# One chunk fewer with the plain down product, and GpSimd's work of the first sequence in another order

### What does this kernel compute?

```python
xn = layernorm(x)                       # x: (32, 2048, 1024) f32
q, k, v = xn @ wq.T, xn @ wk.T, xn @ wv.T        # 16 heads of 64
y = ((q @ k.T) * D) @ v                 # D: causal, gamma[head] ** distance
y = groupnorm_per_head(y) * gn_w + gn_b # statistics over time and head
h = silu(xn @ wg.T) * (xn @ wu.T)       # 3072 hidden, int weights / 127
out = x + y @ wo.T + h @ wd.T
```

### What was edited?

- The plain form is used in chunks 0 and 1 only. Blocks 6 and 7, which were combined behind chunk 2, are loaded into ring slots twice in chunk 1: the extra loads ("e") come ahead of the weights of rows 8 and 16, and are combined at rows 2 to 4 and 13 to 15.
- In chunk 2 the sums of tokens begin at row 10 (`LATE_SUMS`).
- In the first sequence, GpSimd's state comes ahead of the cast and the stagings of a unit; at most 17 stagings are issued before unit 14 and 18 before the end of the units, the rest after the last state.
- The first halves of the attention weights are staged in chunks 2 and 3 (`STAGE_A`), not behind chunks 1 and 2. The second halves are cast by DMA straight into `sums` near the end of chunk 3, and stored to DRAM from there.

```diff
-NCL = 3
+NCL = 2
-COMBINED = ((0, 2, 4), (1, 3, 5), (6, 7))
-N_AT = {q: n for n, q in enumerate((0, 2, 4, 1, 3, 5, 6, 7))}
+COMBINED = ((0, 2, 4), (1, 3, 5))
+EXTRA = {4: 6, 8: 7}
+EXTRA_AT = {2: 6, 13: 7}
+N_AT = {q: n for n, q in enumerate((0, 2, 4, 6, 7, 1, 3, 5))}
+LATE_SUMS = {10: (0,), 11: (1,), 12: (2,), 13: (3,), 14: (4,), 15: (5,), 16: (6, 12), 17: (7,), 18: (13,),
+             19: (8,), 20: (14, 9), 21: (15,), 22: (10,), 23: (11,)}
+STAGE_A = {2: ((17, 0), (19, 1), (21, 2)), 3: ((17, 3), (19, 4), (21, 5))}
...
             for w in range(NW):
+                if f == 1 and w in EXTRA:
+                    out.append(("e", f, EXTRA[w]))
                 out.append(("gu", f, w))
...
+                if loads[i] == ("gu", 4, 0):
+                    for k in range(3):
+                        e.wait_ge(s_cast[k], 32)
+                        e.dma_start(out=dram["s_a"][3 + k], in_=sums[:, 4096 * k:4096 * (k + 1)]).then_inc(a_st, 16)
...
+            def cast_in(j):
+
+                part, kind = divmod(j - 6, 3)
+                o = 4096 * kind + 2048 * part
+                e.dma_start(out=sums[:, o:o + 2048].rearrange("p (a n) -> p a n", a=2),
+                            in_=dram["wa"][j].rearrange("p (a n) -> p a n", a=2)).then_inc(s_cast[kind], 16)
...
+                    if u > 0:
+                        state(s, 2 * u - 2)
+                    if s == 0 and u < 3:
+                        cast(3 * u + 3)
                     if s == 0 and u >= 2:
 
-                        while 14 * staged < 20 * (u - 1):
+                        while 14 * staged < 20 * (u - 1) and staged < (17 if u < 14 else 18):
                             stage(staged)
                             staged += 1
-                    if s == 0 and u < 3:
-                        cast(3 * u + 3)
-                    if u > 0:
-                        state(s, 2 * u - 2)
...
+                while s == 0 and staged < NW + 8:
+                    stage(staged)
+                    staged += 1
...
+                    for fm, j in STAGE_A.get(f, ()):
+                        e.wait_ge(h_ev, 24 * f + fm)
+                        stage_a(j)
+                    if f == NC4 - 1:
+                        e.wait_ge(d_pe, d_pe0(f) + 18)
+                        for kind in range(3):
+                            cast_in(6 + kind)
+                            cast_in(9 + kind)
...
-                    for j in range(6 * f - 6, 6 * f) if 1 <= f < 3 else ():
-                        stage_a(j)
...
+                        if f == 1 and fm in EXTRA_AT:
+                            negate(f, EXTRA_AT[fm])
+                        elif f == 1 and fm - 4 in EXTRA_AT:
+                            store_n(EXTRA_AT[fm - 4])
...
+                        for part in range(3) if f == 1 else ():
+                            if fm - part in EXTRA_AT:
+                                combine(f, EXTRA_AT[fm - part], part)
                         if f < NCL:
                             pass
+                        elif f == NCL:
+                            for j in LATE_SUMS.get(fm, ()):
+                                token_sums(f, j)
```

More of the change, by code:

```diff
@@ L173, in build_nc @@
         staged_a = sem("staged_a")
+        a_st = sem("a_st")
+        s_cast = [sem(f"s_cast{i}") for i in range(3)]
         last_st = sem("last_st")
@@ L226, in proj_in, with d_key @@
         def proj_in(kind, s, hf):
-            return landed[(kind, s, 0)] if hf == 0 else (s_in[("v", "q", "k").index(kind)], 16 * s)
+            i = ("v", "q", "k").index(kind)
+            if hf == 0:
+                return landed[(kind, s, 0)]
+            return (s_cast[i], 32) if s == 1 else (s_in[i], 16 * (s - 1))
+        def d_key(f, q):
+            return ("e" if q in EXTRA.values() and f == 1 else "d", f, q)
         def d_block(f, q, a, c):
-            slot = ring[slot_of[("d", f, q)]]
+            slot = ring[slot_of[d_key(f, q)]]
             return slot[:].rearrange("p (j a c n) -> p j a c n", j=2, a=2, c=2)[:, :, a, c, :]
@@ L331, in wait_released @@
                         e.wait_ge(na_ev, 2 * (N_AT[b] + 1))
+                elif kind == "e":
+                    e.wait_ge(nv_ev, 5 * (N_AT[b] + 1))
+                    e.wait_ge(na_ev, 2 * (N_AT[b] + 1))
                 else:
@@ L343, in ring_load @@
                     src = dram["s_gu"][b]
-                elif kind == "d":
+                elif kind in ("d", "e"):
                     if a == 0:
@@ L353, in ring_load @@
                 else:
-                    e.wait_ge(staged_a, 16 * 12)
+                    e.wait_ge(staged_a, 16 * 6)
                     src = dram["s_a"][("v", "q", "k").index(kind)]
@@ L360, in sums_load @@
                 e.wait_ge(d_pe, d_pe0(4 * s - 1) + (3, 12, 15)[kind])
+                e.wait_ge(a_st, 48)
                 e.dma_start(out=sums[:, 4096 * kind:4096 * (kind + 1)],
@@ L412, in sync_program @@
                     for k in range(3):
-                        sums_load(loads[i][1], k)
+                        if loads[i][1] > 1:
+                            sums_load(loads[i][1], k)
+                if loads[i] == ("gu", 4, 0):
+                    for k in range(3):
+                        e.wait_ge(s_cast[k], 32)
+                        e.dma_start(out=dram["s_a"][3 + k], in_=sums[:, 4096 * k:4096 * (k + 1)]).then_inc(a_st, 16)
             for t, a, ch, step in ((0, 0, 1, 1), (1, 0, 1, 1), (0, 1, 0, 3), (1, 1, 0, 3),
@@ L439, in stage_a @@
             def stage_a(j):
-                hf, part, kind = j // 6, j // 3 % 2, j % 3
-                e.dma_start(out=dram["s_a"][3 * hf + kind][:, 2048 * part:2048 * (part + 1)].rearrange(
+                part, kind = divmod(j, 3)
+                e.dma_start(out=dram["s_a"][kind][:, 2048 * part:2048 * (part + 1)].rearrange(
                     "p (a n) -> a p n", a=2), in_=dram["wa"][j].rearrange("p (a n) -> a p n", a=2)
                     ).then_inc(staged_a, 16)
+            def cast_in(j):
[3 more added lines that the diff above has]
+                            in_=dram["wa"][j].rearrange("p (a n) -> p a n", a=2)).then_inc(s_cast[kind], 16)
             def ln_scale(n):
@@ L563, in negate @@
                 n = N_AT[q]
-                e.wait_ge(*landed[("d", f, q)])
+                e.wait_ge(*landed[d_key(f, q)])
                 wait_n_out(e, n)
@@ L734, in token_sums @@
             def token_sums(f, j):
+                if f == NC4 and j == 0:
+                    e.wait_ge(a_st, 48)
                 if f == NCL and j == 0:
```

### Where does the old version spend its time?

One profiled execution on the slowest core, in us unless ns is written; L12 is line 12 of the kernel. 1 busy time (PEld: TensorE's weight loads), 2 busy tenths in 40 slices (PEclk: granted clock), 3 DMA queues, 4 the chain that ended last, 5 costly groups with the idle time before them and its releaser, 6 DMA issues.

```text
span 3064.1 us, 49243 instructions; the slowest of 8 cores (3052.0 to 3064.1 us)
## 1 busy us (share of the span) xinstructions
PE 2962.5 (97%) x17222; PEld 1518.0 (50%) x17544; DVE 1453.8 (47%) x3208; ACT 473.7 (15%) x792; POOL 560.8 (18%) x755
## 2 busy tenths in 40 slices
PE   6988999899999999999999999999999999999999
PEld 4654444444466544444456654444445664444444
DVE  6874232224377643443547654435354765332323
ACT  2222111111022210010102220101011221010110
POOL 4441301112023130110103222201011324000000
PEclk9999999999999999999999999999999999999999
DMA  9999688989920158778680026796966013858676
GB/s 268 140 151 153 178 268 224 239 225 243 301 85 29 70 173 280 247 234 294 221 296 29 17 100 221 234 292 224 301 222 204 29 43 124 273 190 292 207 249 217
DMA packets 165516, 596.64 MB, mean 195 GB/s; under 512 B 63776, under 2 KB 64544, under 8 KB 110496
## 3 DMA queue, kind: packets, MB, share of 16 engines
q1 hardware_dynamic: 83232, 519.86, 51.7%
q0 software_dynamic: 74688, 58.94, 11.1%
q10 hardware_dynamic: 7360, 14.68, 2.4%
HBM read 572.25 MB, written 75.50 MB: 211 GB/s over the span
## 4 chain that ended last, share of the span: by engine, by line
PE 89%; DVE 5%; issue 4%; DMA 2%; POOL 1%; SPq 0%; DVEq 0%; POOLq 0%
PE pb L1115 41%; PE pb L1180 20%; PE pb L962 11%; PE pb L953 6%; PE pb L1150 5%; DMA sb_xt<-xq 2%; PE pb L1008 1%; PE pb L1024 1%; DVE sb_ut L711 1%; DVE sb_st L628 1%; PE pb L971 1%; PE pb L997 1%; PE pb L981 1%; DVE sb_xn L662 1%; DVE sb_ha L691 0%
## 5 line engine op out<-in xcount | busy, mean ns | idle before, releaser
L1115 PE MATMUL pb<-sb_xn,sb_ring 128*128 128x512 bf16 x6017 | 1328.2, 379 | 18.5 <-DVE sb_ha L856 11.2
L1115 PEld LDWEIGHTS pb<-sb_xn,sb_ring 128*128 128x128 bf16 x6144 | 600.6, 98 | 734.5 <-issue 17.1
L856 DVE SCALAR_TENSOR_TENSOR sb_ha<-pb,sb_silu 128x512 bf16<-128x512 f32 x384 | 265.4, 691 | 728.1 <-PE pb L1115 728.1
L608 ACT ACTIVATE sb_silu<-pb 128x512 f32<-128x512 f32 x384 | 229.2, 597 | 1617.5 <-PE pb L1115 1617.5
L1180 PE MATMUL pb<-sb_ring,sb_ha 128*128 128x512 bf16 x1225 | 288.4, 379 | 1.2
L1180 PE MATMUL pb<-sb_ring,sb_sums 128*128 128x512 bf16 x1225 | 272.4, 379 | 1.2
L473 POOL TENSOR_TENSOR sb_rt<-sb_ut,sb_gm 128x384 bf16<-128x384 f32 x128 | 127.9, 999 | 597.7 <-DVE sb_ut L711 586.1
L962 PE MATMUL pb<-sb_xn,sb_ring 128*128 128x512 bf16 x964 | 221.6, 382 | 9.5 <-issue 8.5
L962 PE MATMUL pb<-sb_xn,sb_sums 128*128 128x512 bf16 x960 | 218.8, 380 | 10.3 <-issue 10.2
L533 POOL DMA_DIRECT2D out<-sb_xt x48 | 26.3, 548 | 927.9 <-DVE sb_xt L785 857.2
L1180 PEld LDWEIGHTS pb<-sb_ring,sb_ha 128*128 128x128 bf16 x1248 | 122.1, 98 | 147.2
(11 more groups left out here) (107 smaller groups left out, 2397.0 us busy)
## 6 DMA issues: line engine op xcount, KB each, us to landing
sb_ring<-s_gu SPq DMA_DIRECT2D x192, 1024.0 KB, 7.5
sb_ring<-s_n SPq DMA_DIRECT2D x182, 1024.0 KB, 6.1
sb_xt<-xq SPq DMA_DIRECT2D x64, 512.0 KB, 10.8
sb_xt<-x SPq DMA_DIRECT2D x64, 512.0 KB, 10.4
out<-sb_xt POOLq DMA_DIRECT2D x60, 512.0 KB, 11.5
sb_ring<-s_d SPq DMA_DIRECT2D x24, 1024.0 KB, 7.6
s_gu<-wgu POOLq DMA_DIRECT2D x12, 1024.0 KB, 48.2
sb_ring<-s_a SPq DMA_DIRECT2D x9, 1024.0 KB, 6.9
```

The costliest lines, as they stand in the source:

```text
L608: e.activation(silu[fm % 2][:], pb[(2 * fm) % 3][:], AF.Silu, scale=INV127).then_inc(g_ev, 1)
L856: e.scalar_tensor_tensor(ha[:, 512 * fm:512 * (fm + 1)], pb[(2 * fm + 1) % 3][:], INV127 * INV127, silu[fm % 2][:], ALU.mult, ALU.mult).th ...
L1115: m = e.matmul(pb[tile % 3][:], wt[:, o:o + 128], xn_at(i, kc), start=kc == 0, stop=kc == 7)
```

### What were the times without the change?

| what | value |
|---|---|
| median of 3 runs | 3074.39 us (3067.56 to 3229.45) |
| profiled execution | 3065.93 us, span of its slowest core 3064.1 us |
| TensorE busy | 2962.5 us, 97% |
| VectorE busy | 1453.8 us, 47% |
| ScalarE busy | 473.7 us, 15% |
| GpSimd busy | 560.8 us, 18% |
| chain that ended last | TensorE 89%, VectorE 5%, issue 4%, DMA 2%, GpSimd 1% |
| mean granted clock | 0.994 to 0.996 on the 8 cores |

### What happened to the run time?

Slower: a run takes 0.51% more time than it did.

The changed kernel is slower by 0.5%: 3087.83 us median against 3068.89 us for the kernel before, in runs side by side, and the ratio is 1.0051 with a 95% interval of 1.0036 to 1.0065. The ratio leaves out executions in which a whole die ran at a lower clock, three of the changed kernel's 19 (3294.24, 3555.54 and 3605.64 us). The page of the profiled execution (3085.44 us, slowest core 0) has these lines.

What follows compares the result with a forecast made beforehand. TensorE, busy 97% of the span, was taken to set the end. Terms 6.8 + 15 + 6 + 7 + 4 - 4 = 35 us off 3074, and a little more for scatter, gave 3036 us, range 3018 to 3060.

Steps and rivals of the forecast that it cites:

- the price of moving DMAs: Chunk 2, six stagings leaving chunk 1's end: 7 us waits, 4 us clock gained; 4 us against for extra loads, late casts.
- Fewer matmuls in chunk 2, 6.8 us: Chunk 2 in the seven-product form: 224 matmuls of 512 columns for 256, 32 fewer at 0.212 us each, worth 6.8 us.
- GpSimd's states first, 15 + 6 us: First sequence's attention: states first, last three stagings put off, remove 15 of 26.0 us waiting and an estimated 6 of low clock.
- The way to the other side: Second sequence's start: six late casts hold GpSimd, some 20 us late twice; chunk 1 loads stall four rows; 3090 us, no separate chance.

### Why was the prediction wrong?

I forecast 3036 us in a range of 3018 to 3060, faster; the kernel took 3087.83 us against 3068.89, ratio 1.0051 (1.0036 to 1.0065), outside the range and on the other side.

Below, a stretch is measured between the tiles of h that VectorE makes, 24 in each feed-forward chunk, one per row: the first attention ends at the first of them, and the last of chunk 3 to the first of chunk 4 spans chunk 3's down product and the attention of the second sequence. Stretches are medians over the profiled cores whose granted clock had no long drop.

**The main cause** is where the stagings of the first halves of the attention weights went. The change puts three casting DMAs from DRAM to DRAM at rows 17 to 21 of chunk 2 and three at the same rows of chunk 3, so that they run beside down products in the seven-product form, which take a 1 MB ring slot for every 16 matmuls, 3.5 us of work (the plain form takes one for every 32). In the later part of chunk 3's down product GpSimd's queue took 26.2% of the DMA engines' time (6.1% before) and a slot's load 18.7 us instead of 6.0. TensorE waited 7.2 us for slots there on core 3. The queue that loads the ring stood for 15.6 us until the last staging had landed, so the load of the second sequence's first weights went out only at 810.8 us, 1 us before the down product ended, and TensorE waited 11.0 + 5.1 us more at the start of that sequence. The same core's granted clock was 0.5, that is 1.2 of 2.4 GHz, for 17 us around these waits. Together the stretch from chunk 3's last row to chunk 4's first grew from 264.2 to 292.0 us. The new way of the attention weights, put alone into the kernel before, gave 292.4 us there and a ratio of 1.0059 (1.0035 to 1.0084). The changed kernel with these six stagings alone put back behind chunk 1 had 264.2 us, slot loads of 5.5 us and a ratio of 0.9955 (0.9925 to 0.9984).

**The step that failed** is the price of moving DMAs. I took 7 us of waits and 4 us of clock off for the six stagings that leave the end of chunk 1, and set 4 us against it for the extra loads in chunk 1 and the late casts. The gain was there and larger: the rows of chunks 2 and 3 fell from 85.2 and 88.9 us to 79.6, 14.9 us in all. But I did not ask where the stagings moved to, put their cost there at nothing, and named only the six casts into `sums` as a danger. The stagings cost 27.8 us in the stretch behind chunk 3's rows, and some 11.6 us in chunk 2's down product, as the next paragraph shows. The casts cost nothing: with them in place and the first halves staged behind chunk 1, the stretch was 264.2 us.

**Fewer matmuls in chunk 2, 6.8 us.** The size was right, but not in this kernel. With the six first halves staged behind chunk 0, and so no staging near, chunk 2's down product took 51.8 us against 58.7 in the plain form, 6.9 less. With three stagings beside it, in the changed kernel, it took 63.4, that is 4.7 more than before and 11.6 more than 51.8. The plain form, which needs a slot half as often, stood the same three stagings with no loss: 58.7 us in the kernel before with the new way of the attention weights alone.

**GpSimd's states first, 15 + 6 us.** The mechanism held, and TensorE's wait for GpSimd's states fell from 26.0 to 7.9 us on the profiled cores and from 17.8 to 8.9 on core 3 of both. The size was read from core 0 of before, the one with the latest first h tile (274.8 us); the median core gained 266.9 - 254.0 = 12.9 us in the change, 11.9 with the new order alone in the kernel before, and lost 6.3 with the order alone undone in the changed kernel. And in more than half of the executions it gives the slowest core little or nothing: 9 of 16 of the changed kernel, and 20 of 32 of the kernel before, have a pair of cores with a mean clock of 0.989 or less. In the traces that have such a pair, the clock is 0.81 for about 160 us of the first attention, and its first h tile comes at 275 us. The median is 3067.3 us with such a pair and 3062.4 without in the kernel before, 3088.3 and 3072.7 in the changed kernel. That GpSimd's backlog hides most of the drop in the kernel before, and little of it in the changed kernel, is argued from these times; the profiled execution of before has no such pair.

**The way to the other side** that I named (casts that hold GpSimd, states that come late, stalled rows in chunk 1) was the wrong one. The median of chunks 0 and 1 was 279.7 us in both kernels, with 288.2 on one core after, and GpSimd issued the six casts in 3.3 us without being held. Its 3090 us lay near the time by accident.

So for a core without the drop the forecast sum becomes gains of 12.9 + 14.9 + 6.9 = 34.7 us and a cost of 27.8 + 11.6 = 39.4 us that stood nowhere in it: 4.7 us slower. Even the executions of the changed kernel without such a pair, with a median of 3072.7 us, lie above the range; most of what is left to 3087.83 us is the pair with the lower clock.

### What carries over to other kernels?

When a change moves DMA traffic off one stage, price the stage that it lands on. A staging that is hidden beside a stage with slack (a slot per 7 us) costs time beside one that needs a slot per 3.5 us; compare the time from issue to landing in both. A stage with slack has only so much of it: with all six first halves staged behind chunk 0, chunks 0 and 1, both in the plain form, took 37.2 us more. A load that waits in an in-order queue for a slow DMA needs that DMA issued more than its loaded landing time ahead, here about 64 us. And a gain is to be checked on the core that is slowest in most executions, not on one profiled core.

### What did the runs show of the hardware?

- Casting from DRAM to DRAM takes more packets and somewhat more DMA time than casting into the core's memory. Two kernels that differ in the six second halves alone, staged to DRAM in one and cast into `sums` in the other, have 74688 packets, 58.94 MB and 63168 packets, 58.89 MB on GpSimd's queue: 11520 fewer for the same data. The packets' time, from the queue's share of each core's span, has a median over the cores of 332 and 319 us of all 16 engines.
- A granted clock of 0.81, for 160 to 162 us, on one pair of cores (0 and 1, or 6 and 7 in the traces), while the other pair of the same die ran at 1.00. On core 0 of the changed kernel TensorE was busy without a pause from 120 to 242 us at 0.81, and busy 13.00 of 13 us from 243 to 256 at 1.00, so the clock rose again with the matmuls going on. The Trainium skill, "TensorE: Matmul & The Clock Gate", section "Seeing it yourself", tells of a peak-current limiter that takes a whole die to 13/16 of 2.4 GHz and holds it while the load lasts. The level agrees with the traces (0.8125); the extent and the duration of this drop do not, as here it was a pair of cores and it ended under load, and the measurement decides.
